# The first mixing layer of a two-image Fourier-layer kernel: all A banks for the tiles, V banks for the forward transform, VectorE copies in fours

**Profiler page.** The page is one execution under the profiler, slowest core; times in us unless marked ns, Lnnn a source line. Parts: engine busy times, 40 slices in busy tenths (PEclk is TensorE's granted clock), DMA queues, the critical chain, the costliest instruction groups (busy, mean ns, idle before and its releaser), DMA issues.

```text
span 924.9 us, 19470 instructions
## 1 busy us (share of the span) xinstructions
PE 770.4 (83%) x7348; PEld 544.2 (59%) x7348; DVE 547.2 (59%) x1004; ACT 463.3 (50%) x890; POOL 79.8 (9%) x64
## 2 busy tenths in 40 slices
PE   5989989787878865999889899896787786778994
PEld 4748785345654543388777688553565453535883
DVE  5965445575656799525520634657466569954454
ACT  4843525424641777444358443561555238953541
POOL 0000000000100000004620000000011000000165
PEclk9989999889999989999979999997999899989997
DMA  8766000004860000013368900000088200000044
GB/s 234 231 254 272 1 1 1 1 1 79 164 126 0 14 2 0 2 46 136 150 235 291 387 1 2 2 1 0 7 157 165 41 1 3 1 1 1 1 179 185
DMA packets 41583, 78.09 MB, mean 84 GB/s; under 512 B 1424, under 2 KB 34448, under 8 KB 35088
## 3 DMA queue, kind: packets, MB, share of 16 engines
q1 hardware_dynamic: 39184, 60.03, 17.9%
q0 software_dynamic: 2304, 16.78, 9.9%
HBM read 56.61 MB, written 20.19 MB: 83 GB/s over the span
## 4 chain that ended last, share of the span: by engine, by line
PE 52%; issue 24%; DVE 15%; ACT 4%; POOL 3%; DMA 1%; POOLq 0%; DVEq 0%; SPq 0%; ACTq 0%
PE bank_v L712 4%; PE bank_a L444 3%; PE bank_v L637 3%; PE bank_v L466 3%; PE bank_a L466 3%; PE bank_a L489 3%; POOL big L1188 3%; PE bank_v L903 3%; PE bank_a L457 2%; PE bank_v L737 2%; DVE big L1622 2%; DVE bn L1519 2%; ACT big L1100 2%; PE bank_a L756 2%; PE bank_a L619 2%
## 5 line engine op out<-in xcount | busy, mean ns | idle before, releaser
L1188 POOL TENSOR_TENSOR big<-big 128x512 f32<-128x512 f32 x44 | 63.1, 1459 | 347.4 <-DVE big L1688 347.4
L824 PE MATMUL bank_a<-cst,big 128*128 128x128 f32 x256 | 43.1, 306 | 27.4 <-DVE big L1622 25.4
L1688 DVE TENSOR_TENSOR big<-bank_a,big 128x512 f32<-128x512 f32 x64 | 40.9, 684 | 40.5 <-PE bank_a L935 40.5
L1100 ACT ACTIVATE big<-bank_a,gs 128x512 f32<-128x512 f32 x64 | 38.7, 688 | 43.6 <-PE bank_a L457 43.6
L1181 POOL DMA_DIRECT2D big<-x x16 | 16.5, 1028 | 493.1 <-DVE big L1587 493.1
L1591 DVE COPY h1w<-bank_v 128x512 f32<-128x512 f32 x64 | 43.7, 687 | 25.3 <-PE bank_v L737 25.3
L1066 ACT ACTIVATE za<-big 128x512 f32<-128x512 f32 x64 | 40.3, 630 | 35.1 <-DVE big L1503 17.0
L824 PEld LDWEIGHTS bank_a<-cst,big 128*128 128x128 f32 x256 | 31.2, 155 | 40.6 <-issue 20.4
L903 PEld LDWEIGHTS bank_v<-wgs,big 128*128 128x128 f32 x384 | 47.0, 203 | 9.1 <-issue 9.1
L1169 ACT ACTIVATE big<-bank_v 128x512 f32<-128x512 f32 x48 | 28.7, 597 | 44.7 <-PE bank_v L903 44.7
L903 PE MATMUL bank_v<-wgs,big 128*128 128x128 f32 x384 | 49.3, 290 | 0.0
(11 more groups left out here) (399 smaller groups left out, 1800.8 us busy)
## 6 DMA issues: line engine op xcount, KB each, us to landing
big<-x SPq DMA_DIRECT2D x16, 1024.0 KB, 17.0
big<-x POOLq DMA_DIRECT2D x16, 1024.0 KB, 8.2
out<-big SPq DMA_DIRECT2D x16, 1024.0 KB, 3.9
za<-x SPq DMA_DIRECT2D x16, 512.0 KB, 4.1
zb<-x SPq DMA_DIRECT2D x16, 512.0 KB, 4.6
head_tables<-big SPq DMA_DIRECT2D x1, 3328.0 KB, 29.0
big<-head_tables SPq DMA_DIRECT2D x1, 3328.0 KB, 12.3
col<-cols SPq DMA_DIRECT2D x1, 933.0 KB, 5.3
```

Source lines behind the costliest of these rows:

```text
L824: last = tr(A(n)[:, N * j:N * j + N], big2[:, at:at + N], ident)
L1100: nc.scalar.activation(dst, src, func, bias=gs[:, turn:turn + 1] if kind == "tile" else 0.0)\
L1188: tt(dst, dst, tile_rows(big1, g), ALU.add).then_inc(out_pool.sem, 1)
L1688: tt(tile_rows(big1, k), A(n)[:, :].rearrange("p (e n) -> p e n", e=2), tile_rows(big1, k), ALU.mult)\
```

**Starting point.**

- median of 3 runs: 932.77 us (930.56 to 933.62)
- the profiled execution: 928.15 us, span 924.9 us
- mean granted TensorE clock: 0.938 of full
- busy: PE / weight loads / DVE / ACT / POOL: 770.4 / 544.2 / 547.2 / 463.3 / 79.8 us
- chain that ended last: PE 52%, issue 24%, DVE 15%, ACT 4%, POOL 3%

**Task.**

```python
h0 = instance_norm(attn, norm2_w, norm2_b)
h1 = fno_layer(h0, mix_wr[0], mix_wi[0], mix_bias[0], mix_sw[0], mix_sb[0], (H, W), norm=True, act=True)
h2 = fno_layer(h1, mix_wr[1], mix_wi[1], mix_bias[1], mix_sw[1], mix_sb[1], (H, W), norm=True)
out = instance_norm(h2, mon_w, mon_b) + attn
# fno_layer: y = instance_norm(spectral_conv(x)) + skip(x);  gelu(y) if act
# spectral_conv: rfft2, product with complex weights on the low modes, irfft2
```

**Patch.**

1. The `p1` units on the A banks are now the 32 tiles alone. `fw` writes bank V2, `zf` bank V3, one bank each, with semaphores of their own; `turn` alternates between banks V0 and V1, so that each turn waits for VectorE's copy of the turn two before.
2. On TensorE a group's order is now tiles, `fw`, two turns, `zf`, two turns (before: tiles, `fw`, `zf`, four turns).
3. VectorE scales `big1` and copies turned tiles four at a time: the four copies of a group come ahead of the four scalings of the next (before: one of each in turn).
4. The four bias products no longer stand between the two row products, but behind the second, in a unit of their own, and VectorE adds the bias inside `mix(0)`, after its first product.

ScalarE's order of instructions stays.

```diff
-            ("inv1", 8), ("p1", 48), ("zh", 4), ...
+            ("inv1", 8), ("p1", 32), ("zh", 4), ...
...
-            ("rows", 2), ("o0", 2), ("var0", 1), ("inv1", 8), ("h1t", 32), ("zh", 4), ...
+            ("rows", 2), ("turned", 4), ("o0", 2), ("var0", 1), ("inv1", 8), ("zh", 4), ...
...
                     pe.wait_ge(vec_done.sem, vec_done.free(b, n))
-                    for q in range(4 * k):
-                        mm(V(n)[:, 2 * N + q:2 * N + q + 1], W("skip")[:, N - 32 * q:2 * N - 32 * q], sm[:, 33:34],
-                           start=True, stop=True)
                     mm(V(n)[:, at], ones, diag[:, at], start=True, stop=True).then_inc(vec_full.sem, 1)
+                n = VU("turned")
+                pe.wait_ge(vec_done.sem, vec_done.free(b, n))
+                for q in range(4):
+                    last = mm(V(n)[:, q:q + 1], W("skip")[:, N - 32 * q:2 * N - 32 * q], sm[:, 33:34], start=True, stop=True)
+                last.then_inc(vec_full.sem, 4)
...
                 def turn(g):
-                    n = VU("h1t", g)
-                    pe.wait_ge(act_done.sem, act_done.emptied(b, p1_unit("tile", g)))
-                    pe.wait_ge(vec_done.sem, vec_done.free(b, n))
+                    pe.wait_ge(act_done.sem, act_done.emptied(b, AU("p1", g)))
+                    if g >= 2:
+                        pe.wait_ge(turn_done.sem, turn_done.at(b, g - 1))
                     for j in range(4):
                         at = TILE * g + N * j
-                        last = tr(V(n)[:, N * j:N * j + N], big2[:, at:at + N], ident)
-                    last.then_inc(vec_full.sem, 1)
+                        last = tr(banks_v[g % 2][:, N * j:N * j + N], big2[:, at:at + N], ident)
+                    last.then_inc(turn_full.sem, 1)
...
                         k = group - 2
-                        n = p1_unit("fw", k)
-                        pe.wait_ge(vec_done.sem, vec_done.emptied(b, VU("h1t", 4 * k + 3)))
-                        pe.wait_ge(act_done.sem, act_done.free(b, n))
+                        pe.wait_ge(turn_done.sem, turn_done.at(b, 4 * k + 4))
+                        if k >= 1:
+                            pe.wait_ge(along_done.sem, along_done.at(b, 4 * k))
...
-                        last.then_inc(act_full.sem, 1)
+                        last.then_inc(along_full.sem, 4)
+                    if 1 <= group <= GROUPS:
+                        turn(4 * group - 4)
+                        turn(4 * group - 3)
                     if group >= 3:
 
                         k = group - 3
-                        n = p1_unit("zf", k)
-                        pe.wait_ge(act_done.sem, act_done.emptied(b, p1_unit("fw", k)))
-                        pe.wait_ge(act_done.sem, act_done.free(b, n))
+                        pe.wait_ge(along_done.sem, along_done.at(b, 4 * k + 4))
+                        if k >= 1:
+                            pe.wait_ge(back_done.sem, back_done.at(b, 4 * k))
                         for j in range(4):
                             at = TILE * (k % 2) + N * j
-                            last = tr(A(n)[:, N * j:N * j + N], fwr[:, at:at + N], ident)
-                        last.then_inc(act_full.sem, 1)
+                            last = tr(banks_v[3][:, N * j:N * j + N], fwr[:, at:at + N], ident)
+                        last.then_inc(back_full.sem, 4)
                     if 1 <= group <= GROUPS:
-                        for j in range(4):
-                            turn(4 * (group - 1) + j)
+                        turn(4 * group - 2)
+                        turn(4 * group - 1)
...
-                link(ts(gs[:, 96:100], V(n)[:, 2 * N:2 * N + 4], W("mixsb")[:, 0:1], None, ALU.add))
                 link_done(tt(hc[0:1, 0:N], hc[0:1, 0:N], V(n)[0:1, N:2 * N], ALU.add), n)
...
-                mix(0)
-                for g in range(TILES + 4):
-                    if g < TILES:
-                        at = slice(TILE * g, TILE * g + TILE)
-                        dve.wait_ge(act_done.sem, act_done.emptied(b, p1_unit("tile", g)))
-                        ts(big1[:, at], big1[:, at], ay, sm[:, 49:50], ALU.mult, ALU.add).then_inc(y_scaled.sem, 1)
-                    if g >= 4:
-                        k = g - 4
-                        dve.wait_ge(vec_full.sem, vec_full.full(b, VU("h1t", k)))
-                        v.tensor_copy(h1w[:, TILE * (k % 4):TILE * (k % 4) + TILE], V(VU("h1t", k))[:, :]).then_inc(vec_done.sem, 1)
+                def turned_bias():
+
+                    n = VU("turned")
+                    dve.wait_ge(vec_full.sem, vec_full.full(b, n + 3))
+                    ts(gs[:, 96:100], V(n)[:, 0:4], W("mixsb")[:, 0:1], None, ALU.add).then_inc(vec_done.sem, 4)
+
+                mix(0, turned_bias)
+                for n in range(GROUPS + 1):
+                    if n >= 1:
+                        for k in range(4 * n - 4, 4 * n):
+                            dve.wait_ge(turn_full.sem, turn_full.at(b, k + 1))
+                            v.tensor_copy(h1w[:, TILE * (k % 4):TILE * (k % 4) + TILE], banks_v[k % 2][:, :])\
+                                .then_inc(turn_done.sem, 1)
+                    if n < GROUPS:
+                        for g in range(4 * n, 4 * n + 4):
+                            at = slice(TILE * g, TILE * g + TILE)
+                            dve.wait_ge(act_done.sem, act_done.emptied(b, AU("p1", g)))
+                            ts(big1[:, at], big1[:, at], ay, sm[:, 49:50], ALU.mult, ALU.add).then_inc(y_scaled.sem, 1)
```

More of the change, by code:

```diff
@@ L129 @@
 AU = Units([("st1", 32), ("st2", 8), ("xft", 4), ("xct", 2), ("rh", 4), ("wh", 4), ("pta", 1), ("whb", 2), ("ptb", 1), ("whc", 2), ("inv0", 8), ("y", 16),
-            ("inv1", 8), ("p1", 48), ("zh", 4), ("inv2", 8), ("p2", 16),
+            ("inv1", 8), ("p1", 32), ("zh", 4), ("inv2", 8), ("p2", 16),
             ("x2t", 32), ("abx", 8), ("af", 4), ("lead", LEAD), ("znt", 4), ("zz", 32)])
 VU = Units([("s2", 1), ("s2w", 1), ("s1t", 1), ("group", 2), ("s2t", 1), ("rows_gn", 1), ("xft", 4), ("sbc", 1), ("gram", 1), ("rh", 4), ("sc", 2), ("wh", 8), ("u", 2), ("bsum", 1), ("fy", 4), ("inv0", 8), ("mean", 1), ("y", 16),
-            ("rows", 2), ("o0", 2), ("var0", 1), ("inv1", 8), ("h1t", 32), ("zh", 4), ("hc", 2), ("hm", 4), ("o1", 2), ("var1", 1),
+            ("rows", 2), ("turned", 4), ("o0", 2), ("var0", 1), ("inv1", 8), ("zh", 4), ("hc", 2), ("hm", 4), ("o1", 2), ("var1", 1),
             ("inv2", 8), ("p2", 16), ("gn2", 1), ("bias", 2), ("ab", 16), ("zmean", 1), ("z", 4), ("zvar", 3), ("gate", TILES - LEAD)])
@@ L163 @@
 FIRST_PASS = first_pass()
-def p1_unit(kind, k):
-    return AU("p1", FIRST_PASS.index((kind, k)))
 def group_unit(name, n, j):
@@ L224, in bc @@
     return v.to_broadcast(shape)
-DVE_STEPS = 59
+DVE_STEPS = 58
 def build(nc, x, const, places, cols, vec, proj, kernels_dram, out):
@@ L326, in build @@
         shares_ready, gram_ready, gram_used = sig("shares_ready", 1), sig("gram_ready", 1), sig("gram_used", 2)
+        turn_full, turn_done, along_full, along_done, back_full, back_done = (
+            sig(n, m) for n, m in (("turn_full", 32), ("turn_done", 32), ("along_full", 32), ("along_done", 32),
+                                   ("back_full", 32), ("back_done", 32)))
         rows_ready, mixed, osq_ready = sig("rows_ready", 2), sig("mixed", 12), sig("osq_ready", 4)
@@ L731, in turn @@
                 def turn(g):
-                    n = VU("h1t", g)
-                    pe.wait_ge(act_done.sem, act_done.emptied(b, p1_unit("tile", g)))
-                    pe.wait_ge(vec_done.sem, vec_done.free(b, n))
+                    pe.wait_ge(act_done.sem, act_done.emptied(b, AU("p1", g)))
+                    if g >= 2:
+                        pe.wait_ge(turn_done.sem, turn_done.at(b, g - 1))
                     for j in range(4):
                         at = TILE * g + N * j
-                        last = tr(V(n)[:, N * j:N * j + N], big2[:, at:at + N], ident)
-                    last.then_inc(vec_full.sem, 1)
+                        last = tr(banks_v[g % 2][:, N * j:N * j + N], big2[:, at:at + N], ident)
+                    last.then_inc(turn_full.sem, 1)
                 for group in range(GROUPS + 3):
                     if group < GROUPS:
-                        layer_tiles(A, p1_unit("tile", 4 * group), act_done, act_full, m1s[:, :], big1, group, False)
+                        layer_tiles(A, AU("p1", 4 * group), act_done, act_full, m1s[:, :], big1, group, False)
                     if 2 <= group < GROUPS + 2:
                         k = group - 2
-                        n = p1_unit("fw", k)
-                        pe.wait_ge(vec_done.sem, vec_done.emptied(b, VU("h1t", 4 * k + 3)))
-                        pe.wait_ge(act_done.sem, act_done.free(b, n))
+                        pe.wait_ge(turn_done.sem, turn_done.at(b, 4 * k + 4))
+                        if k >= 1:
+                            pe.wait_ge(along_done.sem, along_done.at(b, 4 * k))
```

(19 more changed lines are left out.)

**Forecast.** The prediction took TensorE to set the pace of the stage. Its terms, 2.5 + 2.9 - 1.1 + 1.0, gave 5.3 us per image, 10.6 for two, so 922.2 us, range 918 to 928.

**Effect.** The kernel now needs 1.4% less time.

The changed kernel takes 918.28 us (917.24 to 919.77, 4 runs), the kernel before 931.66 us (928.50 to 933.62, 4 runs): the ratio is 0.9861 with a 95% interval from 0.9838 to 0.9883, so 11 to 15 us less. In the profiled executions the span goes from 924.9 to 915.5 us at a mean granted clock of 0.938 and 0.937.

A forecast was written before the change was run, and what follows sets the result against it.

The forecast's parts named there:

- main mechanism: TensorE sets the stage's pace; giving fw bank V2 removes its wait for ScalarE, net 0.5 us in each of five groups.
- The wait of fw: Steady groups, TensorE: fw stands 0.86 us, some 0.7 real, until ScalarE empties an A bank; the change removes that wait.
- Two banks for the turns: With turns on two banks, the fourth turn waits about 0.2 us; net gain 0.5 us per group, 2.5 per image.
- The first groups: Start of the stage in each image: the first groups, without zf, gain nothing.
- The end of the stage: Last two groups: fw's 2.71 us wait falls to about 0.95, turns keep the clock; last fw 2.9 us earlier.
- The last zf: End of the stage: the last zf must wait until V3 is emptied, 1.1 us lost per image.
- Ahead of mix(0): VectorE's 1.26 us wait and 0.22 us addition leave the chain; the addition returns inside mix(0); 1.0 us gained per image.
- The sum: Per image 2.5 + 2.9 - 1.1 + 1.0 = 5.3 us; two images 10.6, so 922.2 us.
- The other side: Steady groups: new waits for V0 and V1 drop the clock, 6.8 us lost against 5.3 gained, 936 us; slower 0.05.

**Why the prediction was right, and where its steps were off.**

The forecast was 922.2 us in a range from 918 to 928, 1.1% faster than before. The kernel takes 918.28 us, 1.4% faster, just inside the range. Its main mechanism held. The term for the end of the stage came out near its size for a reason that is only half the one given, and the gain of the first groups and the clock behind the last `zf` were missed.

The main cause of the gain: TensorE sets the pace of this stage, and its product `fw`, the forward transform along one axis, no longer waits in each group until ScalarE has emptied an A bank. With `fw` alone put back on the A banks both stages together are 10.9 us longer, of the 13.0 that they gained. This needs VectorE's copies in fours to pay, since the turns now have two banks: with copies and scalings in turn the stages are 9.8 us longer. Taken alone, the copies in fours bring a third of the gain in whole time, and the new banks nothing measurable. TensorE's new order, with `zf` between the pairs of turns, was in no run by itself. Per steady group:

| which parts are in | steady group | whole time against before |
|---|---|---|
| none | 6.45 us | 1 |
| all, but fw on the A banks | 6.75 us | 1.0047 (1.0029 to 1.0064) |
| all, but copies and scalings in turn | 6.27 us | 1.0024 (0.9993 to 1.0055) |
| copies in fours alone | 6.45 us | 0.9954 (0.9924 to 0.9985) |
| all | 5.82 us | 0.9861 (0.9838 to 0.9883) |

**The wait of fw.** The prediction read it as 0.86 us idle, of which some 0.7 real, because matmuls overlap. That size was too small: with `fw` alone put back on the A banks the group went from 5.82 to 6.75 us, so the wait costs 0.93 us, more than the idle time shown. Six such waits in each of two images are 11.2 us, and the stages of that run were 10.9 us longer; this is the largest single term.

**Two banks for the turns.** They were to cost 0.2 us per group. Measured, from `fw` to the next group's tiles: 3.33 us before (244.88 to 248.21), 3.62 after (239.99 to 243.61), so 0.3 us. Net 0.63 us per steady group where 0.5 was forecast, and 2.7 us over the five groups where 2.5 was. The Trainium skill, "PSUM — Partial Sum Buffer", section "Summary: rules for kernel authors", says to read PSUM in a different bank from the one that a running matmul writes, and to guard by bank. This kernel keeps to it by its semaphores, and what it costs is in the traces: with copies and scalings in turn the fourth turn stands idle for 0.40 us until the copy of its bank has ended. No run here leaves the guard out.

**The first groups.** "Gain nothing" was wrong. In the second image, where the tiles of the second group ran slowly in both kernels, the first `fw` comes 0.93 us earlier after the first tile (13.42 for 14.35) and the next 0.2 us (5.82 for 6.02). The third group, which has the first `fw`, already had the full wait for its A bank, and the new waits of its turns, 0.7 us with no `zf` between them, lie behind that `fw`. In the first image the gain is 2.4 us, since the tiles and turns of the second group took 1.75, 2.01 and 2.05 us before and 1.17, 1.16 and about 2.7 with two new waits after. The other 1.4 us are the clock in these two executions, and not the change.

**The end of the stage.** Forecast: the last `fw` 2.9 us earlier. Measured 3.1 to 3.2 us, but the reason given for half of it doesn't stand. The prediction took the slow turns (3.01 us) for a consequence of the 2.71 us wait, so that a shorter wait would keep the clock. The kernel before with only the bias products moved had the same 2.71 us wait and turns of 1.91 us, in both images. What the order of VectorE gives there, at equal clock, is 1.4 us (10.78 us for the last two distances in that run, 9.42 in the kernel before with copies in fours alone), and the banks and TensorE's order 0.5 us more (8.96). The rest, 1.3 us, was a low clock in the profiled run of the kernel before. So 1.8 us of the 2.9 are earned, and that the total fits is luck. Whether a wait of 2.71 us brings the low clock stays open: it did in two images and not in two others.

**The last zf.** Forecast 1.1 us lost, measured 1.01 in both images (4.74 for 3.73). That the clock would fall behind it was not foreseen: the eight transposes after the stage took 6.0 us instead of 4.57. With the last `zf` in another bank both losses were gone from the trace (3.72 and 4.57 us), so 2.4 us per image is what this one bank costs in the traces. Only two images show this, so that something else kept the clock up in them is not excluded. The whole time didn't resolve it (ratio 0.9865, 0.9822 to 0.9907).

**Ahead of mix(0).** Forecast 1.0 us per image, measured 1.2 to the first sum (5.15 to 3.98 us from the first row product). One detail was missed: TensorE's sums now start 0.2 us later after VectorE's first product, because they wait for the addition of the bias to free its bank. Another is that the prediction had VectorE end last there, which it did in one image of four. In the second image of the changed kernel TensorE waited 0.15 us for its last product, and 1.3 us were left at the end of the sums. In the first image, and in both with only the bias products moved, the sums waited for no product once begun. They took 13.5 or 13.6 us for 13.1 at a granted clock of 0.82 or 0.83 for 0.87, and 0.7 to 0.9 us were left.

**The sum.** The prediction had 5.3 us per image, 4.3 of them in the stage. The two traces show 7.2 and 5.9 us in the stage and 1.2 ahead of it, 15.4 us for both images; measured against the 60.0 us that the unchanged stage took in the run with the bias products alone, at a kinder clock, the stage's own gain is 3.8 to 5.3 us, which is about the forecast. The terms at equal clock add up to about 4.4: 0.9 and 2.7 us for the first `fw` and the five groups behind it, 1.8 at the end, less 1.0 for the last `zf`. The timed difference of 13.4 us lies between the 9.4 us by which the profiled span fell and those 15.4. It rests on four runs of each kernel; against the median of the 31 later runs of the kernel before, 929.49 us, the four of the changed kernel are 11.2 us faster, and then the forecast of 10.6 is hardly off. How the clock shares in it can't be split further: spans moved by a few us with it in stretches that the change doesn't touch.

**The other side.** The rival, that new short waits in the steady groups would drop the clock, did not come: over 29 us of steady groups of the first image the changed kernel shows this row (start:end, length, busy PE, PEld, DVE, ACT, POOL, then granted clock 1.00):

```profile
223.00:252.00 29.00, 28.65 (x490) 19.71 (x485) 21.96 (x40) 18.19 (x30) 4.32 (x5) 1.00 0.96 177
```

TensorE is busy for 28.65 of 29 us, and in the second image the granted clock is 1.00 from the first turn to the last `zf` (664.68 to 712.00 us). The Trainium skill, "TensorE: Matmul & The Clock Gate", section "A second HAM failure mode: psum-queue depth-cycling", tells of a kernel in which small idle times between groups, from cycling through PSUM banks, made the clock go up and down. The steady groups here don't show it, at 1.00; with the two idle times of 1.27 and 1.18 us around the last `zf` the clock did fall, in the second of them or just behind, in all six images of the changed kernel and its two variants that kept that `zf` in V3 (`fw` on the A banks, copies and scalings in turn).

**What to carry to other kernels.**

Ask of a shared ring of banks which product stands behind an eviction that it has no use for: one bank of its own for `fw` was worth 0.93 us in a group of 6.75 us, seen in the trace as an idle time ended by another engine's eviction of something else. Giving banks away makes the remaining ones turn over faster, so the engine that empties them must do so back to back: here the new banks without copies in fours brought nothing measurable in whole time, and the copies without the new banks a third of it (0.9954 against 0.9861), at the end of the stage and not in its groups. At the end of a pipeline look at each single bank once more, since nothing else is left there to fill the wait.

**What the runs showed of the hardware.**

The same instructions ran at either clock level from one profile to the next. The inverse transform of the second layer, first image, took 13.1 us in the changed kernel, with 0.50 over the 6 us in which TensorE was busy throughout, and 10.4 us before. Right ahead of it TensorE had done the same instructions in both. With the last `zf` moved it took 10.5 us in the first image and 13.0 in the second. What sets this stays open. It moves the whole time of unchanged kernels by up to 1.4% (922.4 to 935.0 us), so a part worth 2 us was seen only by start times within the stage, not in medians of six to ten runs.
